# The rstd rows of four norms spread by TensorE matmuls into PSUM instead of through DRAM

**Profiler page.** One profiled execution on the slowest core, in us unless ns is written; L12 is line 12 of the kernel. 1 busy time (PEld: TensorE's weight loads), 2 busy tenths in 40 slices (PEclk: granted clock), 3 DMA queues, 4 the chain that ended last, 5 costly groups with the idle time before them and its releaser, 6 DMA issues.

```text
span 856.1 us, 20676 instructions; the slowest of 8 cores (846.9 to 856.1 us)
## 1 busy us (share of the span) xinstructions
PE 708.5 (83%) x8346; PEld 328.6 (38%) x8346; DVE 639.8 (75%) x1109; ACT 528.3 (62%) x934; POOL 37.1 (4%) x58
## 2 busy tenths in 40 slices
PE   6697848898898999898797889999798977567755
PEld 3232413353454344345343434545243544122222
DVE  6499993999986699998847899997782366651436
ACT  6442551265886346879776746596865668565337
POOL 8500000000000000000000000000000000000000
PEclk9798978999999999999899999999999999869887
DMA  4532423125543474323415671132447321236114
GB/s 104 155 97 65 107 58 82 32 57 133 115 91 90 113 175 107 97 76 86 89 31 152 137 196 43 47 77 65 84 115 177 77 59 30 56 87 143 31 35 136
DMA packets 60194, 79.33 MB, mean 93 GB/s; under 512 B 11178, under 2 KB 59755, under 8 KB 60100
## 3 DMA queue, kind: packets, MB, share of 16 engines
q1 hardware_dynamic: 59156, 77.38, 37.0%
q10 hardware_dynamic: 944, 0.63, 0.3%
HBM read 35.22 MB, written 9.83 MB: 53 GB/s over the span
## 4 chain that ended last, share of the span: by engine, by line
DVE 35%; PE 26%; DMA 15%; SPq 10%; issue 8%; ACT 5%; POOL 0%; DVEq 0%; POOLq 0%; ACTq 0%
DVE conv L1531 19%; PE bank L1099 6%; DMA r_b<-rstd_row_b 6%; PE bank L1174 4%; PE sums_b L1237 4%; PE b_banks L1099 4%; SPq L1052 3%; PE b_banks L1297 3%; DMA x_in<-in_x 2%; SPq L1056 2%; DMA r_a<-rstd_row_a 2%; ACT hidden L1424 2%; PE sums_a L1107 2%; DMA shifted<-g 2%; DVE hidden L1584 2%
## 5 line engine op out<-in xcount | busy, mean ns | idle before, releaser
L1531 DVE SCALAR_TENSOR_TENSOR conv<-mid,w_dw,conv 128x1568 f32<-128x1568 f32 x160 | 291.3, 1844 | 1.7
L1424 ACT ACTIVATE hidden<-b_banks 128x1176 f16<-128x1176 f32 x64 | 74.1, 1158 | 28.8 <-PE b_banks L1099 28.6
L1099 PE MATMUL bank<-conv,w_proj_gated 128*32 128x392 f32 x720 | 85.8, 509 | 3.0 <-DVE x_and_squares L1554 3.0
L1297 PE MATMUL b_banks<-shifted,w_combo 128*32 128x392 f32 x768 | 76.5, 508 | 13.9 <-DMA shifted<-g 13.5
L1209 PE MATMUL bank<-conv,w_proj_gated 128*32 128x392 f32 x240 | 85.6, 510 | 0.0
L1099 PE MATMUL bank<-xc_a,w_exp 128*32 128x392 f32 x672 | 72.7, 513 | 15.4 <-DVE xc_a L1507 9.6
L1099 PE MATMUL b_banks<-xn,w_q 128*32 128x392 fp8e5 x768 | 56.1, 371 | 35.3 <-DVE xn L1576 19.1
L1430 ACT ACTIVATE hidden<-hidden 128x1176 fp8e5<-128x1176 f16 x64 | 76.2, 1193 | 12.6 <-DVE hidden L1584 12.6
L1174 PE MATMUL bank<-phases_on,w_toeplitz 128*32 128x392 f32 x768 | 74.6, 517 | 11.2 <-DMA phases_on<-phases 11.2
L1355 ACT ACTIVATE mid<-bank 128x392 f32<-128x392 f32 x84 | 40.4, 498 | 61.6 <-PE bank L1099 49.2
L1174 PE MATMUL bank<-phases,w_toeplitz 128*32 128x392 f32 x768 | 73.6, 493 | 1.8 <-ACT phases L1363 1.5
(11 more groups left out here) (176 smaller groups left out, 1129.2 us busy)
## 6 DMA issues: line engine op xcount, KB each, us to landing
phases_on<-phases SPq DMA_DIRECT2D x128, 101.5 KB, 2.3
shifted<-g SPq DMA_DIRECT2D x64, 149.6 KB, 2.7
x_in<-in_x SPq DMA_DIRECT2D x64, 147.0 KB, 3.1
shifted<-g SPq DMA_DIRECT2D x32, 199.5 KB, 2.9
x_plus_norm<-x_in SPq DMA_DIRECT2D x32, 147.0 KB, 2.5
r_b<-rstd_row_c SPq DMA_DIRECT2D x32, 147.0 KB, 3.0
r_b<-rstd_row_b SPq DMA_DIRECT2D x32, 147.0 KB, 3.0
r_b<-rstd_row_d SPq DMA_DIRECT2D x32, 147.0 KB, 3.1
```

What stands on the lines that cost most here:

```text
L1099: last = mm(o[j:j + QUAD, :], weights[:, j:j + QUAD], x, start=start, stop=stop)
L1297: last = mm(rows(PB[32 * u:32 * u + 32, m, 0:TW]), WC[:, u // 2, 32 * m:32 * m + 32], SH[t % 2][:, u, :].rearrange("p (h w) -> p h w", w=G ...
L1424: f(Y16[t % 2][:, :, :], PB[:, 0:NHC, 0:TW], ACT.Copy).then_inc(sem["up_evacuated"], 1)
L1531: v.scalar_tensor_tensor(out=acc, in0=src, scalar=WDW[:, k, j:j + 1], in1=acc, op0=ALU.mult, op1=ALU.add).then_inc(convolved, 1)
```

**Old kernel.**

| | us |
|---|---|
| median of 3 runs (lowest to highest) | 871.3 (858.18 to 906.59) |
| profiled execution, its own time | 858.0 |
| its span on the slowest core (core 6) | 856.1 |
| spans of the eight cores | 846.9 to 856.1 |

**Computes.**

```
_ln_c(v): (v - mean over the 96 channels) / sqrt(var over channels + 1e-6)   # at every one of 56x56 positions
_ln_t(t): the same over the channels of a token, eps 1e-5
x = x + L0_conv(_ln_c(x))      # 1x1 to 576, BN, SiLU, depthwise 3x3, BN, SiLU, squeeze-excite, 1x1 to 96, BN, + its input
t = t + L0_ffn(_ln_t(t))       # 96 -> 384 -> 96, fp8 products, fp16 sums
x = x + L1_conv(_ln_c(x))      # 1x1, GroupNorm over the image, GELU, four shifted 1x1, GELU, sum, GroupNorm, 1x1
t = t + L1_ffn(_ln_t(t))
```

**Change tried.** For norm a of the first image and norms 0, 1 and 2 of the last, the store to DRAM and the eight fetches are gone. In their place TensorE multiplies the 32 rstd rows by a selecting matrix with a single row of ones, once for each of a tile's four rows of 98 and each of three quarters of 32 output partitions: 12 matmuls per tile, into a bank of the ring, from where VectorE's multiplication reads the rstd. In SyncE's program the ten late weight loads stood behind the first image's last fetch; they now stand where its rstd store was. The other norms go through DRAM as before.

```diff
 "TIMES" of SP:
-        fetch_a, first image: (2720, 2767, 2815, 2862, 3029, 3078, 3261, 3309)
+        fetch_a, first image: ()
-        rstd 0/1/2 and fetch 0/1/2, last image: one store and eight fetches each
 "TIMES" of PE:
+        "spread_a": ((2909, 2957, 3140, 3189, 3237, 3286, 3450, 3498),),
+        "spread 0": ((), (), (), (63411, 63459, 63771, 64025, 64311, 64360, 65185, 65233)),
+        "spread 1": ((), (), (), (67234, 67282, 67543, 67592, 67853, 67902, 68163, 68211)),
+        "spread 2": ((), (), (), (75169, 75218, 75522, 75741, 75973, 76204, 76282, 76786)),
...
-USES_RING = ("center_a", "center", ...
+USES_RING = ("spread_a", "spread", "center_a", "center", ...
...
+    SPREAD = sb("spread_select", [128, QUAD], fp32)[C:128, :]
+        setup_then(dve, v.tensor_copy(SPREAD, ident[C:128, C:128]))
...
+        def spread_rows(out, prev, th, q, t):
+            pe.wait_ge(sem[f"rstd_{th}"], at(NEWT * (q + 1)))
+            wait_bank(pe, prev)
+            rows_in = Y["b" if th == "b" else "a"]
+            for j in range(VT):
+                one = SPREAD[:, VT * t + j:VT * t + j + 1].to_broadcast([VR, QUAD])
+                for g in range(NQ):
+                    last = mm(out[QUAD * g:QUAD * g + QUAD, j * VW:(j + 1) * VW], one, rows_in, start=True, stop=True)
+            last.then_inc(sem["rows_spread"], 1)
...
     fetches = [(frame - (L == 2), L, t) for frame in range(NIMG + 1)
                ...
-               for t in tiles if 0 <= frame - (L == 2) < NIMG]
+               for t in tiles if 0 <= frame - (L == 2) < NIMG - 1]
...
             elif name == "rstd_a":
-                sp.wait_ge(sem["normed_a"], at(NT * n))
-                rstd_out("a", "a", "a", n + 1)
+                if n == 0:
+                    sp.wait_ge(sem["small_zeroed"], N_SMALL)
+                    sp.wait_ge(sem["rows_cleared"], 1)
+                    for dst, src in late_loads:
+                        sp.dma_start(dst, src).then_inc(sem["late_loaded"], 16)
+                else:
+                    sp.wait_ge(sem["normed_a"], at(NT * n))
+                    rstd_out("a", "a", "a", n + 1)
...
             elif name == "norm_a":
-                buf, loaded, count = rows_of(n, t)
-                dve.wait_ge(loaded, 16 * count)
+                if n == 0:
+                    dve.wait_ge(sem["rows_spread"], t + 1)
+                    buf = ring[bank][0:C, 0:TW]
+                else:
+                    buf, loaded, count = rows_of(n, t)
+                    dve.wait_ge(loaded, 16 * count)
...
             elif name == "norm":
-                dve.wait_ge(rstd_loaded["b"][t % 2], at(16 * (fetch_of[m, L, t] // 2 + 1)))
+                if m == NIMG - 1:
+                    dve.wait_ge(sem["rows_spread"], NT * (L + 1) + t + 1)
+                    buf = ring[bank][0:C, 0:TW]
+                else:
+                    dve.wait_ge(rstd_loaded["b"][t % 2], at(16 * (fetch_of[m, L, t] // 2 + 1)))
+                    buf = RB[t % 2][:, :]
```

More of the change, by code:

```diff
@@ L70 @@
         "fetch_a": (
[1 row of a table removed]
+            (),
             (10823, 10870, 11193, 11419, 11644, 11870, 12266, 12408),
@@ L608 @@
 LEAD = {
-    1: ("load_x", "reload_x", "center_a", "var_a", "rstd_a", "fetch_a", "norm_a", "x_plus", "save_s", "expand 0", "expand 1", "dw 0 1"),
+    1: ("load_x", "reload_x", "center_a", "var_a", "rstd_a", "fetch_a", "spread_a", "norm_a", "x_plus", "save_s", "expand 0", "expand 1", "dw 0 1"),
     0: ("expand 2", "dw 1 0", "dw 1 1", "dw 2 0", "dw 2 1", "silu2 0", "silu2 1", "silu2 2", "texp 0", "texp 1",
@@ L612 @@
         "rstd 0"),
-    -2: ("fetch 2", "norm 2", "up 1", "quant 1", "down 1", "add 1", "store"),
+    -2: ("fetch 2", "spread 2", "norm 2", "up 1", "quant 1", "down 1", "add 1", "store"),
 }
 WHOLE = ("rstd_a", "rstd", "se1a", "se1", "se2", "se3", "gn", "gn_spread", "gn_var", "gn_affine", "gn_weights", "root")
-USES_RING = ("center_a", "center", "expand", "texp", "tconv", "se2", "proj", "down", "fold")
+USES_RING = ("spread_a", "spread", "center_a", "center", "expand", "texp", "tconv", "se2", "proj", "down", "fold")
 def lead_of(family):
@@ L642, in with_banks @@
     read_at = {(i, step): time for engine in ("DVE", "ACT") for time, i, step in plan[engine]
-               if engine == "ACT" or step[0] == "x1"}
+               if engine == "ACT" or step[0] in ("x1", "norm", "norm_a")}
+    readers = {"proj": "x1", "spread": "norm", "spread_a": "norm_a"}
     last = {bank: None for bank in range(RING)}
@@ L654, in with_banks @@
             last[bank] = (step, i)
-            reader = ("x1", step[1]) if step[0] == "proj" else step
+            reader = (readers.get(step[0], step[0]), *step[1:])
             bank_of[i, reader] = bank
@@ L761, in program @@
     GNP = small_b[0:C, 400:404]
-    names = """rows_zeroed small_zeroed rows_cleared bn3_folded weights_loaded w1_centred proj_loaded late_loaded setup_dve setup_pool pads_zeroed bias_row bn1_diagonal bn1_spread
+    names = """rows_zeroed small_zeroed rows_cleared bn3_folded weights_loaded w1_centred proj_loaded late_loaded setup_dve setup_pool pads_zeroed bias_row bn1_diagonal bn1_spread rows_spread
         centered_a squared_a varsummed_a seed_a rstd_a rstd_stored_a normed_a xplus_a
@@ L774, in program @@
     sem = {n: nc.alloc_semaphore(n) for n in names}
-    rstd_loaded = {th: [nc.alloc_semaphore(f"rstd_loaded_{th}{n}") for n in range(2)] for th in ("a", "b", "first")}
+    rstd_loaded = {th: [nc.alloc_semaphore(f"rstd_loaded_{th}{n}") for n in range(2)] for th in ("a", "b")}
     x_loaded = [nc.alloc_semaphore(f"x_loaded{n}") for n in range(XSLOTS)]
@@ L911, in wait_bank @@
             pe.wait_ge(sem["layer0_done"], at(NPR * i + a[0] + 1))
+        elif name == "spread_a":
+            pe.wait_ge(sem["normed_a"], a[0] + 1)
+        elif name == "spread":
+            L, t = a
+            if L == 1:
+                pe.wait_ge(sem["normed_b"], at(NT * (i - 1) + t + 1))
+            else:
+                pe.wait_ge(sem["normed_f"], at(ffn(L // 2, i - 2 if L else i - 1) + t + 1))
     def vector_newton(y, v, tmp, s, base):
@@ L943, in rows_of @@
     def rows_of(n, t):
-        if n == 0 and t % 4 >= 2:
-            return RB[t % 2][:, :], rstd_loaded["first"][t % 2], t // 4 + 1
-        return RA[t % 2][:, :], rstd_loaded["a"][t % 2], NT // 2 * n - NT // 4 + t // 2 + 1 if n else t // 4 + 1
+        return RA[t % 2][:, :], rstd_loaded["a"][t % 2], NT // 2 * (n - 1) + t // 2 + 1
     def sync_steps(sp):
@@ L994, in sync_steps @@
                 else:
[L995 to L1001, removed]
+                    sp.wait_ge(sem["normed_a"], at(NT * n + t - 1))
+                rstd_in("a", "a", t, n, *rows_of(n, t)[:2])
             elif name == "save_s":
@@ L1137, in tensor_steps @@
                     last.then_inc(sem["bn1_spread"], 1)
+            elif name == "spread_a":
+                spread_rows(ring[bank], prev, "a", 0, arg[0])
+            elif name == "spread":
+                L, t = arg
+                th, q = ("b", 2 * b) if L == 1 else ("b", 2 * e + 1) if L else ("c", b)
+                spread_rows(ring[bank], prev, th, q, turned(t) if L == 2 else t)
             elif name == "expand":
@@ L1473, in seed @@
             dve.wait_ge(sem[f"rstd_{th}"], at(NEWT * q))
-            dve.wait_ge(sem[f"rstd_stored_{th}"], at(16 * q))
+            dve.wait_ge(sem[f"rstd_stored_{th}"], at(16 * {"a": q - 1, "b": min(q, 2 * NIMG - 2), "c": q}[th]))
             s = f"seed_{th}"
@@ L1561, in vector_steps @@
                     if has_next:
-                        dve.wait_ge(sem["rstd_stored_a"], at(16 * (n + 1)))
+                        dve.wait_ge(sem["rstd_stored_a"], at(16 * n))
                     seed("c", a, EPS_LNT, "a")
@@ L1568, in vector_steps @@
                 m = e if L == 2 else b
-                dve.wait_ge(rstd_loaded["b"][t % 2], at(16 * (fetch_of[m, L, t] // 2 + 1)))
+                if m == NIMG - 1:
+                    dve.wait_ge(sem["rows_spread"], NT * (L + 1) + t + 1)
+                    buf = ring[bank][0:C, 0:TW]
+                else:
+                    dve.wait_ge(rstd_loaded["b"][t % 2], at(16 * (fetch_of[m, L, t] // 2 + 1)))
+                    buf = RB[t % 2][:, :]
                 if L == 1:
-                    v.tensor_tensor(tile(XCB, t), tile(XB, t), RB[t % 2][:, :], ALU.mult)\
+                    v.tensor_tensor(tile(XCB, t), tile(XB, t), buf, ALU.mult)\
                         .then_inc(sem["normed_b"], 1)
@@ L1575, in vector_steps @@
                     dve.wait_ge(sem["up_done"], at(ffn(L // 2, m) + t - 1))
-                    v.tensor_tensor(XN8[t % 2][0:C, :], tile(XC2, turned(t)) if L else tile(XC0, t), RB[t % 2][:, :], ALU.mult,
+                    v.tensor_tensor(XN8[t % 2][0:C, :], tile(XC2, turned(t)) if L else tile(XC0, t), buf, ALU.mult,
                                     saturate=False).then_inc(sem["normed_f"], 1)
@@ L1683, in program @@
```

(2 more changed lines are left out.)

**Estimate beforehand.** DRAM round-trip waits at both ends of the span were taken to be on the chain, with engines full in the middle; 5 + 1 + 4 + 2 = 12 us off the profiled 858 gives 846, stated as 848 us, range 837 to 862.

**After the run.** Change in run time: +1.8%.

The changed kernel is slower: 878.18 us median of four runs (874.41 to 891.53), against 868.76 us for the kernel before in the same rounds (median of four, 858.18 to 906.59). The ratio is 1.0181, 95% interval 1.013 to 1.0233: a loss, though whether it is over 2% stays open. Timed once more in other rounds it was 874.94 us against 860.93 us, 1.0162 (1.0124 to 1.02). The profiled execution took 878.42 us, and its eight cores 861.6 to 876.6 us.

What follows compares the result with a forecast made beforehand.

Steps and rivals of the forecast that it cites:

- its largest chance: Whole kernel: time within 2% of the kernel before, chance 0.70; faster by over 2% 0.25, slower by over 2% 0.05.
- The price of a tile's spread: 12 matmuls per tile, 24 passes in float32: upper bound 2.4 us, estimated 1.2 us as the spread alternates between three groups.
- Norm 1: Last image: store and fetches go, TensorE with 8 x 1.2 us more sets the pace; 4 of some 10 us gained.
- Norm 0: Last image: one trip through DRAM saved, mostly hidden by other work; counted as 1 us gained.
- Start: First image: reload of x goes out 5 to 7 us sooner, depthwise convolutions about 6 us sooner; counted as 5 us gained.
- Norm 2: Last image, end: 1.37 and 2.66 us go; first tile saves 2.8 us, some lost to TensorE; 2 us gained.
- The strongest way to the other side: Spread at 2.4 us x 8 on TensorE; last image loses 10 us a norm, start gains nothing: 883 us; over-2% loss 0.05.
- nothing changes in the middle of the kernel: Middle, between the two ends of the span: the engines are full, so no change was counted.

**Why the prediction was wrong.**

The forecast was 848 us, a gain of 12 us; measured was a loss, ratio 1.0181, and 13.2 us from the first Newton (the last operation that makes the first image's rstd) to the end in the median over the cores. That the loss stayed near 2%, where the forecast put its largest chance, is no merit: it lies on the other side. The main cause is that the matmuls which replace the fetches take TensorE's time in stages where TensorE then sets the pace. In the last image's norm 1, on one core, TensorE was busy 11.11 of 20.0 us before and is busy 19.71 of 22.2 us now; the median core took 4.8 us more for that norm's stage. With a quarter of these matmuls in all three of the last image's norms the kernel's ratio fell to 1.0055, with twice as many it rose to 1.0589, with the same order, banks and waits; with none of them (the last image through DRAM again) the last image's stages took what they took before.

- **The price of a tile's spread was about right.** The prediction took 2.4 us from the variance matmuls as a bound and halved it because the spread alternates between three column groups: 1.2 us. Measured are 0.87 us where the granted clock is 1.0 (the 2.4 GHz level) and 1.52 us at the 1.2 GHz level. The Trainium skill's page TensorEngine Tiling (Array Packing), section Key Properties, says that different tiles of the array can load weights and multiply in parallel. By that rule, the trace agrees: 24 passes over three column groups take 0.036 us each at the full clock, while the variance passes of the same width, in one group, took 52.4 us / 512 = 0.10 us each. The two also differ in rows, 32 against 128, and no run here parts the one from the other.
- **Norm 1: the gain was sized wrongly, this is the step that failed most.** The prediction said that of some 10 us of fetch waits 4 were left as gain after 8 x 1.2 us of matmuls. So it counted 10 us taken off and charged 6 for the matmuls. The runs show about 5 and 10. From a quarter of the matmuls (78.5 us) to all of them (86.0 us) the stage grows by 7.5 us, so 10 us for all; carried on to no matmuls at all (an extrapolation), the stage would take 76 us against 81.1 us before. Minus 5 and plus 10 give the 4.8 us lost; the forecast was 4 us gained. Some 3 of the 10 us come with the clock, which the prediction did not have: on cores with 10.2 us at the lower level between this norm's Newton and its last multiplication, the step from a quarter to all was 5.2 us (78.1 to 83.3), so 7 us for all, and the other cores of the changed kernel had 17.1 or 20.5 us. Why the fetch waits were worth only 5 us was not tested; other work of the stage, which ran beside them, may have bound next.
- **Norm 0: forecast 1 us gained, measured 4.5 us lost.** The prediction took the trip through DRAM as hidden and put the matmuls at nothing, in a stage where TensorE was already busy 17.3 and ScalarE 17.4 of 22.6 us and the three PSUM banks served both. With the spread written to two other banks 1.7 us came back, with a quarter of the matmuls 1.4 us; the remainder was not taken apart.
- **Start: forecast 5 us gained, measured 2.6 us lost.** The prediction saw the reload of x that VectorE waited for 7.27 us, issued behind the fetches and the ten weight loads, but not that two earlier reloads, which had stood in front of the fetches, now stand behind these loads. On core 5 these two were issued from 24.57 us on, and VectorE, in order, waited 4.97 us for the first of them, until 30.8 us, with six tiles of the norm behind it (start us, us, instruction, idle before it):

```profile
24.57 1.00 SPq L1082 DMA_DIRECT2D x_in<-in_x  x2
...
30.80 0.56 DVE L1544 TENSOR_TENSOR x_in<-x_in,xc_a 96x392 f32<-96x392 f32 x1 [4.97 <-DMA x_in<-in_x]
```

  With the loads moved behind these reloads the first depthwise operation came 3.2 us sooner in its stage, still only 0.6 us sooner than before; VectorE then waits up to 3.68 us for spreads that take 1.52 us at the lower clock and stand behind TensorE's expansion matmuls. The prediction put the eight spreads of the start at nothing.
- **Norm 2: forecast 2 us gained, measured 0.5 us lost, and 0.1 us gained when traced again.** The first tile does come sooner, 1.2 to 1.9 us after the Newton where it was 4.5 to 6.0, and the eight spreads, busy 9.7 to 12.0 us, give it back: with a quarter of them the stage was 3.3 us shorter than before, with twice as many 10.3 us longer. The prediction charged them 2 us, the first spread included; by the step from a quarter to all, 3.8 us, all of them cost some 5.
- **The strongest way to the other side named the right mechanism**, TensorE which feeds every step and three shared banks, with a chance of only 0.05 for a loss over 2%. It asked for 2.4 us a tile; a loss came at 0.87 to 1.52 us. Its time was also added up wrongly: three norms at 10 us each over 858 give 888 us, not 883.

The prediction said that nothing changes in the middle of the kernel. About 1.5 us there and 1.3 us between norms 0 and 1 are not explained one by one; the latter holds the last two spreads of norm 0, which stand after image 2's Newton.

**What to carry to other kernels.**

Here a round trip through DRAM cost latency (1.4 us for the store, 2.6 to 3.9 us for a fetch) and no compute engine's time; the matmuls that replaced it cost a busy engine 0.87 to 1.52 us for every tile. Compare, stage by stage, the engine's free time with the whole of what is added, at both of its clocks, before counting the latency as gain, and ask how much other work already ran beside the waits. When instructions leave an in-order queue, look at what now stands in front of what: here ten weight loads came to stand ahead of two reloads that VectorE waits for.

**What was not expected of the hardware.**

Filling TensorE more did not raise its clock. In norm 1 the engine was busy 11.11 of 20.0 us at a granted clock of 0.83 before, and 19.71 of 22.2 us at 0.62 after the change. From norm 1's Newton to the start of its last multiplication the eight cores of the changed kernel fall into groups by it: 19.7 to 19.8 us for the three cores with 10.2 us at the lower level, about 22.2 us for the four with 17.1 us, 25.1 us for the one with 20.5 us. In norm 2, when the changed kernel was traced again, it was 32.0 to 32.3 us with about 22.6 us at the lower level, 35.4 to 35.5 us with all of it, and 33.7 us on the one core with 28.2 us. What a stage bound by TensorE costs thus differs by 3 to 5 us from core to core with the clock. In the kernel before the same stage took 15.4 to 20.1 us, but with 3.4 to 6.8 us at the lower level and in no order with it.

TensorE was also granted a third level, 0.81, on some cores of an execution and not on others of the same die. With only the first image's norm spread, core 3 (first line) had it for 160 us in the middle of the kernel and core 4 (second line) did not (stretch, length, busy us of PE, PEld, DVE, ACT and POOL, granted clock, DMA share, GB/s):

```profile
498.00:657.00 159.00, 157.02 (x1706) 75.95 (x1702) 130.77 (x229) 105.69 (x178) 2.87 (x5) 0.81 0.34 83
498.00:657.00 159.00, 144.18 (x1810) 70.53 (x1806) 130.46 (x233) 111.19 (x191) 2.87 (x5) 1.00 0.38 92
```

Core 2 had it with core 3; cores 0 and 1, of the same die, did not. In four of the variants' traces two or four cores had such a stretch of 155 to 160 us and took 652 to 669 us from the first depthwise operation to the last image's norm 0, the rest 642 to 654. No core had it in the traces of the kernel before and of the changed kernel in its first rounds; in the two traces of the second timing it came to 15 to 45 us a core. In the last image's norms no core had it in any trace. On the chip where these four were timed, two or more cores had a mean clock of 0.915 or less in 5 of 13 executions of the kernel before and in 20 of 23 of the four variants; on the chip of the second timing in none of 7 and none of 8. So TensorE's extra work may bring these stretches about more often and add to the timed loss; that was not tested, and it does not touch the stages of the last image.
